# Cosine layer of a four-layer graph network: the mask summed into the dots on TensorE, one VectorE pass in place of two, and the steps at stage ends moved

## The chip, the cores and the metric

One core of one Trainium2 chip runs the whole network on eight graphs of 2048 nodes with 64 features each. The metric is the device time of one execution in microseconds (us). The engines are named as in the profile: PE (TensorE matmul), PEld (its weight loads), DVE (VectorE), ACT (ScalarE), POOL (GpSimd) and SP (SyncE, which issues the DMAs here).

## The reference

Four attention layers follow each other, each with a residual sum and a layer norm; `adj` is a 2048 x 2048 matrix of zeros and ones per graph. The change touches the last layer, cut here to what it computes:

```python
# layer 0 (NODES): softmax over a row of leaky_relu(src_i + dst_j), masked; elu; norm
# layer 1 (LINE): the same with a softmax over a column; elu
# layer 2 (ATTEND): 4 heads, scores = q k^T / 8, leaky_relu, masked, softmax over a row
def _L3_gnn_ref(x, adj, beta, bias):           # layer 3 (COSINE)
    norm2 = jnp.linalg.norm(x, ord=2, axis=2, keepdims=True)
    dots = jnp.einsum('bnd,bmd->bnm', x, x)
    denom = jnp.einsum('bni,bmi->bnm', norm2, norm2) + bias
    cos = beta * (dots / denom)
    mask = (1.0 - adj.astype(x.dtype)) * -1000000000.0
    P = jax.nn.softmax(cos + mask, axis=1)     # over a column
    return jnp.einsum('bnm,bmd->bnd', P, x)
x = _layernorm(x + _L3_gnn_ref(x, adj, beta, bias))
```

## The kernel before

The graphs are taken in four pairs. A pair passes through eight stages: NODES, LINE, ATTEND and COSINE, each for the first graph of the pair and then for the second. In NODES, LINE and COSINE a stage is 16 tiles of 128 rows or columns by 2048; in ATTEND it is 64 tiles (4 heads of 16). Every engine has one queue, written out in program order by hand: `tile` or `run` gives the order within a tile, and the engines meet only at semaphores.

A tile of the column layers (LINE and COSINE, `columns_tensor`, `columns_scalar`, `columns_vector`) goes as follows. In COSINE, PE multiplies a tile's features with those of all nodes into PSUM, 1024 columns at a time (`dots`, L1081); ACT makes the reciprocal of the product of the norms by Ln and Exp (`recip`, L1164 and L1167), two tiles ahead; DVE multiplies dots, minus beta and reciprocal (`times_recip`, L1223) out of PSUM; PE puts the transposed mask, by a product with an identity, into the same PSUM banks (`edges`, L1070); DVE adds the mask to the product and takes the running minimum (`add_mask`, L1239); ACT takes the exponential with its sum (`exp`, L1171); DVE normalises the values (L1205, L1210); PE multiplies (`product`, L1097). Two PSUM pairs of 1024 columns are used in turn, four items to a tile. LINE has no `dots`, `recip` and `times_recip`; its ACT makes the leaky scores (`leaky`, L1147) instead.

Beside the tiles of a stage the engines also take steps for its neighbours, at slots: half a tile each in the short stages, a tile in ATTEND. `finish_at` places the steps that end the stage before (residual, activation, layer norm: `finish_vector`, `finish_scalar`, with ACT and DVE alternating); `unit_at` places the units that make the operands of the stage after (`prepare_tensor` on PE, `prepare_out` on ACT or DVE). Each step waits for the one before it, and whatever stands behind it in its engine's queue waits too. At the end of a row layer (NODES, ATTEND) the last product is copied (`copy_product`, L877), folded with the layer's weights on PE (L775), copied (`copy_fold`, L886), turned back (L785) and summed (`mix`, L986), all ahead of the first exponential of the column layer that follows.

## Time and profile before

| | us |
|---|---|
| median of 3 runs (5765.07 to 5773.04) | 5765.84 |
| the profiled execution | 5769.29 |
| its span, first to last instruction | 5767.5 |
| PE busy | 5129.1 (89%) |
| ACT busy | 4636.9 (80%) |
| DVE busy | 4472.7 (78%) |

The busy shares are means over stages with different limits, so the stage tells more than the sum. 1.8 us of the profiled execution lie outside its span. The three runs differ by up to 0.14%.

### The profile page before, as it was taken

What the parts mean: (1) busy time and instruction counts of PE and PEld (TensorE: products, weight loads), DVE (VectorE), ACT (ScalarE), POOL (GpSimd) and SP (SyncE); (2) the same over time, 40 slices, a digit from 0 to 9 for tenths busy, and PEclk for the clock granted to TensorE, in tenths of its full rate; (3) what the DMA queues carried; (4) which work ended last, traced back from release to release, by engine and by line L of the source; (5) the groups of instructions that cost most, each with busy time, mean ns of one, the idle gap of its engine ahead of it and who ended that gap; (6) DMA issues with size and microseconds to landing.
All of it is one profiled execution on the core that took longest, in us unless ns stands there. A gap on an engine that the chain in (4) does not pass through costs nothing. (4 is left out here: it accounts for less than half of the span.)

```text
span 5767.5 us, 90091 instructions
## 1 busy us (share of the span) xinstructions
PE 5129.1 (89%) x36012; PEld 3012.5 (52%) x36012; DVE 4472.7 (78%) x7116; ACT 4636.9 (80%) x4911; POOL 24.1 (0%) x16
## 2 busy tenths in 40 slices
PE   6789999987778999998877899999887789999987
PEld 5446656543544665654354466565435446656542
DVE  6878777778877777777887777777788777787778
ACT  6778888878878888887887888887788778888777
POOL 0000000000000000000000000000000000000000
PEclk9989999999989999999998999999998899999999
DMA  4200000000410000000051000000005100000000
GB/s 153 94 1 1 1 1 1 1 1 23 158 69 1 1 1 1 1 1 1 23 175 52 1 1 1 1 1 1 1 23 183 44 1 1 1 1 1 1 1 8
DMA packets 55391, 149.16 MB, mean 26 GB/s; under 512 B 38208, under 2 KB 38592, under 8 KB 38592
## 3 DMA queue, kind: packets, MB, share of 16 engines
q1 hardware_dynamic: 54976, 143.41, 7.2%
q8 instruction: 287, 4.70, 0.3%
q14 instruction: 128, 1.05, 0.1%
HBM read 139.20 MB, written 4.19 MB: 25 GB/s over the span
## 5 line engine op out<-in xcount | busy, mean ns | idle before, releaser
L967 DVE COPY turned<-ps 128x512 f32<-128x512 f32 x1792 | 1139.3, 685 | 718.3 <-PE ps L749 715.9
L749 PE MATMUL ps<-ident,probs 128*128 128x128 f32 x10240 | 1328.0, 282 | 192.1 <-ACT probs L856 94.8
L749 PEld LDWEIGHTS ps<-ident,probs 128*128 128x128 f32 x10240 | 1117.1, 142 | 694.0 <-issue 392.9
L847 ACT ACTIVATE probs<-ps,head_bias 128x1024 f32<-128x1024 f32 x1024 | 1138.0, 1112 | 357.8 <-PE ps L723 347.8
L856 ACT ACTIVATE probs<-probs,lowest 128x2048 f32<-128x2048 f32 x640 | 1283.8, 2006 | 0.7 <-DVE lowest L945 0.6
L763 PE MATMUL ps<-turned,nodes 128*64 128x256 f32 x10240 | 1261.0, 389 | 4.1 <-ACT folded_in L877 2.2
L723 PE MATMUL ps<-feat_t,query 64*128 64x512 f32 x4096 | 1032.3, 615 | 4.0 <-DVE lowest L1239 2.6
L763 PEld LDWEIGHTS ps<-turned,nodes 128*64 128x64 f32 x10240 | 688.1, 138 | 398.4 <-issue 120.0
L955 DVE CUSTOM_DVE_ANT_0 probs<-probs,mask,lowest 128x1024 f32<-128x1024 f32 x512 | 657.7, 1285 | 76.1 <-DVE lowest L955 2.5
L868 ACT ACTIVATE turned<-ps 128x512 f32<-128x512 f32 x768 | 451.7, 601 | 232.1 <-PE ps L749 232.0
L955 DVE CUSTOM_DVE_ANT_0 probs<-probs,mask 128x1024 f32<-128x1024 f32 x512 | 622.5, 1216 | 5.3 <-ACT probs L847 5.3
L1097 PE MATMUL ps<-turned,v_norm 128*64 128x512 f32 x2048 | 552.4, 665 | 64.0 <-DVE v_norm L1210 56.2
L723 PEld LDWEIGHTS ps<-feat_t,query 64*128 64x128 f32 x4096 | 374.8, 188 | 441.4 <-issue 420.3
L1070 PE MATMUL ps<-ident_b,mask 128*128 128x128 fp8e5 x4096 | 328.8, 230 | 249.5 <-DVE turned L1223 186.6
L1171 ACT ACTIVATE turned<-turned,lowest 128x2048 f32<-128x2048 f32 x256 | 509.9, 1992 | 45.7 <-DVE lowest L1239 45.5
L1070 PEld LDWEIGHTS ps<-ident_b,mask 128*128 128x128 fp8e5 x4096 | 250.1, 103 | 484.5 <-DVE turned L1223 319.5
L1223 DVE SCALAR_TENSOR_TENSOR turned<-ps,less_beta,probs 128x1024 f32<-128x1024 f32 x256 | 317.0, 1279 | 98.2 <-PE ps L1081 97.3
L1239 DVE CUSTOM_DVE_ANT_0 turned<-ps,turned,lowest 128x1024 f32<-128x1024 f32 x256 | 328.7, 1284 | 38.2 <-DVE lowest L1239 1.5
L1239 DVE CUSTOM_DVE_ANT_0 turned<-ps,turned 128x1024 f32<-128x1024 f32 x256 | 311.5, 1217 | 9.0 <-PE ps L1070 8.4
L945 DVE CUSTOM_DVE_ANT_0 probs<-probs,mask 128x2048 f32<-128x2048 f32 x128 | 292.6, 2286 | 13.4 <-ACT probs L837 12.9
L1147 ACT ACTIVATE turned<-query,row_bias 128x2048 f32<-128x2048 f32 x128 | 255.2, 1994 | 53.4 <-PE ps L1097 43.1
L1097 PEld LDWEIGHTS ps<-turned,v_norm 128*64 128x64 f32 x2048 | 134.9, 146 | 274.5 <-issue 185.0
(134 smaller groups left out, 3753.7 us busy)
## 6 DMA issues: line engine op xcount, KB each, us to landing
adj_in<-in_adj SPq DMA_DIRECT2D x128, 1024.0 KB, 4.8
nodes<-in_x SPq DMA_DIRECT2D x8, 512.0 KB, 4.2
out<-tmp_a SPq DMA_DIRECT2D x8, 512.0 KB, 3.9
wv_sb<-in_wv SPq DMA_DIRECT2D x2, 64.0 KB, 2.2
probs<-in_wq_t SPq DMA_DIRECT2D x2, 64.0 KB, 2.3
probs<-in_wk_t SPq DMA_DIRECT2D x2, 64.0 KB, 2.4
probs<-in_bv SPq DMA_DIRECT2D x1, 128.0 KB, 3.2
w_sb<-in_w SPq DMA_DIRECT2D x2, 32.0 KB, 2.0
```

The costliest lines, as they stand in the source:

```text
L723: mm = pe.matmul(ps[:, S0 + col:S0 + col + BANK], query[rows, head % 2, t * P:(t + 1) * P], feat_t[rows, s, col:col + BANK], start=True, s ...
L749: mm = pe.transpose(ps[:, at + u * P:at + (u + 1) * P], probs[:, r.slot(n), j * P:(j + 1) * P], ident[:])
L763: mm = pe.matmul(ps[half:half + D, O0:O0 + 2 * P], nodes[:, s, j, :], turned[:, p % 2, j, :], start=(j < 2), stop=(j >= T - 2))
L847: act.activation(probs[:, r.slot(n), cols], ps[:, S0 + hf * HALF:S0 + (hf + 1) * HALF], ACT.Prelu, bias=head_bias[:, s, t, head:head + 1], ...
L856: act.activation(probs[:, r.slot(n), :], probs[:, r.slot(n), :], ACT.Exp, bias=lowest[:, n % SLOTS, 1:2], scale=-1.0, accum_out=denom[:, t ...
L868: act.activation(turned[:, p % 2, j0:j0 + size, (n % 2) * P:(n % 2 + 1) * P], ps[:, at:at + size * P].rearrange("p (a b) -> p a b", a=size ...
L955: dve.tensor_tensor_reduce(row, row, mask[:, s, t, hf * HALF:(hf + 1) * HALF], GROW, first, ALU.add, ALU.min, lowest[:, n % SLOTS, hf:hf + ...
L967: dve.tensor_copy(turned[:, p % 2, j0:j0 + size, (n % 2) * P:(n % 2 + 1) * P], ps[:, at:at + size * P].rearrange("p (a b) -> p a b", a=siz ...
L1070: mm = pe.matmul(ps[:, at + u * P:at + (u + 1) * P], mask_f[:, s, hf * 8 + u, t * P:(t + 1) * P], ident_b[:], start=(u % 4 == 0), stop=(u ...
L1097: mm = pe.matmul(ps[up * D:(up + 1) * D, C0 + bank * BANK:C0 + (bank + 1) * BANK], v_norm[:, n % GROUP, :], probs_t[:, n % GROUP, q * BANK ...
L1171: act.activation(probs_t[:, n % GROUP, :], probs_t[:, n % GROUP, :], ACT.Exp, bias=lowest[:, n % 2, 1:2], scale=-1.0, accum_out=denom[:, n ...
L1239: dve.tensor_tensor_reduce(dst, ps[:, at:at + HALF], dst, GROW, first, ALU.add, ALU.min, lowest[:, n % 2, hf:hf + 1]).then_inc(c_used, 1)
```

## The change

In COSINE one VectorE pass of two goes. Beta is multiplied into a copy of the transposed features (`scaled`), made by a second copy in `prepare_out`; `dots` multiplies that copy with the features; `edges` then adds the mask, times a negative identity, into the same PSUM sum. DVE takes product with the reciprocal and running maximum in one operation (`times_recip`), and a small operation negates the maximum (`less_highest`), for which ACT's `exp` waits. A PSUM pair now belongs to one half of a tile.

The end of a row layer (`tail`) now stands inside the first two tiles of the column layer; ACT starts that layer's first operations (`lead_next`) after its last evacuations; the slots of the finishing steps and of the units are written out in tables, several of them moved; ACT and PE wait for operands by groups of four tiles and no longer for all of a stage.

```diff
-        def finish_at(k):
-            return (0, 7, 0, 5, 1, 4, 0, 5)[k % PAIR]
...
+        FINISH_SLOTS = (
+            (0, 1, 1, 2, 2, 3, 4),
+            (7, 8, 8, 9, 10, 11, 12, 13, 14, 15, 16, 17, 18, 19, 20),
+            (3, 4, 5, 6, 7, 8, 9, 10, 11, 12, 13, 14, 15, 15, 15),
+            (5, 6, 6, 7, 8, 9, 10, 11, 12),
+            (1, 2, 3, 4, 5, 6, 7, 8, 9),
+            (6, 7, 8, 9, 10, 11, 12),
+            (3, 4, 5, 6, 7, 8, 9),
+            (8, 9, 10, 11, 12, 13, 14),
+        )
+        TURN_SLOTS = (1, None, None, 8, 4, None, None, 6)
...
+                if layer == COSINE and u < 4:
+                    if by_act:
+                        eng.activation(scaled[s][:, chunk], src, ACT.Identity, scale=beta_scale[:])
+                    else:
+                        eng.tensor_scalar(scaled[s][:, chunk], src, beta_scale[:], None, ALU.mult)
...
-                    mm = pe.matmul(ps[:, at + up * BANK:at + (up + 1) * BANK], feat_t[rows, s, t * P:(t + 1) * P],
-                                   feat_t[rows, s, col:col + BANK], start=True, stop=True)
-                mm.then_inc(c_dots, 1)
+                    pe.matmul(ps[:, at + up * BANK:at + (up + 1) * BANK], scaled[s][rows, t * P:(t + 1) * P],
+                              feat_t[rows, s, col:col + BANK], start=True, stop=False, skip_group_check=True)
...
+                eye = minus_ident_b if cosine else ident_b
...
-                dve.scalar_tensor_tensor(probs_t[:, n % GROUP, cols], ps[:, at:at + HALF], less_beta[:],
-                                         r.recip(n)[:, cols], ALU.mult, ALU.mult).then_inc(c_used, 1)
...
+                dve.tensor_tensor_reduce(probs_t[:, n % GROUP, cols], ps[:, at:at + HALF], r.recip(n)[:, cols],
+                                         GROW, first, ALU.mult, ALU.max, lowest[:, n % 2, hf:hf + 1]).then_inc(c_used, 1)
+
+            def less_highest(n):
+
+                dve.wait_ge(c_used, r.used(n, 1))
+                dve.tensor_scalar(lowest[:, n % 2, 2:3], lowest[:, n % 2, 1:2], -1.0, None,
+                                  ALU.mult).then_inc(c_highest, 1)
...
+            def tail(n):
+                if n == 0:
+                    copy_product(r.steps // 2 - 1)
+                else:
+                    copy_fold(r.steps // FOLD - 1)
...
                 if n == r.steps - 1:
                     copy_product(n // 2 - 1)
-                    lead_next(0)
...
                 exp(n + 1)
+                if n == r.steps - 1:
+                    lead_next(0)
```

The DVE queue in one tile of COSINE, before (`ISA` is the operation that the profile calls CUSTOM_DVE_ANT_0; the rows with 128x1 read its running minimum or maximum):

```order
L1223 SCALAR_TENSOR_TENSOR turned<-ps,less_beta,probs 128x1024 x2
L1239 ISA turned,lowest<-ps,turned 128x1024
L1239 ISA lowest 128x1
L1239 ISA turned,lowest<-ps,turned,lowest 128x1024
L1239 ISA lowest 128x1
L1205 RECIPROCAL inv<-denom 128x1
L1210 TENSOR_SCALAR v_norm<-nodes,inv 128x64
```

The same tile now (`probs` holds the reciprocal):

```order
L1288 ISA turned,lowest<-ps,probs 128x1024
L1288 ISA lowest 128x1
L1288 ISA turned,lowest<-ps,probs,lowest 128x1024
L1288 ISA lowest 128x1
L1294 TENSOR_SCALAR lowest<-lowest 128x1
L1252 RECIPROCAL inv<-denom 128x1
L1257 TENSOR_SCALAR v_norm<-nodes,inv 128x64
```

Two passes of 1024 columns are gone, and one operation on a single column is new.

The ACT queue where ATTEND ends and COSINE begins, before (`denom` is the exponential's sum):

```order
L856 ACTIVATE probs,denom<-probs,lowest 128x2048
L877 ACTIVATE folded_in<-ps 128x256
L1164 ACTIVATE probs<-query,cos_cols,norms 128x2048
L1167 ACTIVATE probs<-probs 128x2048
L868 ACTIVATE turned<-ps 128x4x128
L1164 ACTIVATE probs<-query,cos_cols,norms 128x2048
L1167 ACTIVATE probs<-probs 128x2048
L877 ACTIVATE folded_in<-ps 128x256
L886 ACTIVATE part<-ps 128x512
L1171 ACTIVATE turned,denom<-turned,lowest 128x2048
```

And now, at the same place:

```order
L884 ACTIVATE probs,denom<-probs,lowest 128x2048
L905 ACTIVATE folded_in<-ps 128x256
L896 ACTIVATE turned<-ps 128x4x128
L1204 ACTIVATE probs<-query,cos_cols,norms 128x2048
L1207 ACTIVATE probs<-probs 128x2048
L1204 ACTIVATE probs<-query,cos_cols,norms 128x2048
L1207 ACTIVATE probs<-probs 128x2048
L905 ACTIVATE folded_in<-ps 128x256
L1211 ACTIVATE turned,denom<-turned,lowest 128x2048
L914 ACTIVATE part<-ps 128x512
```

The last evacuation (L868, now L896) stands ahead of both reciprocals, and the copy of the fold (L886, now L914) behind the first exponential.

The PE queue at that place, before, from the last transposes of ATTEND to the second tile's products:

```order
L749 MATMUL ps<-ident,probs 128x128 x16
L1081 MATMUL ps<-feat_t 128x512 x4
L1070 MATMUL ps<-ident_b,mask 128x128 x16
L763 MATMUL ps<-turned,nodes 64x256 x16
L775 MATMUL ps<-folded_in,wv_sb 64x512 x2
L785 MATMUL ps<-ident,part 128x2x64 x4
L1081 MATMUL ps<-feat_t 128x512 x4
L1070 MATMUL ps<-ident_b,mask 128x128 x16
```

And now:

```order
L771 MATMUL ps<-ident,probs 128x128 x16
L1110 MATMUL ps<-feat_t,adj_in 128x512 x4
L1119 MATMUL ps<-minus_ident_b,mask 128x128 x16
L785 MATMUL ps<-turned,nodes 64x256 x16
L1110 MATMUL ps<-feat_t,adj_in 128x512 x4
L1119 MATMUL ps<-minus_ident_b,mask 128x128 x16
L797 MATMUL ps<-folded_in,wv_sb 64x512 x2
L1110 MATMUL ps<-feat_t,adj_in 128x512 x4
L1119 MATMUL ps<-minus_ident_b,mask 128x128 x16
L807 MATMUL ps<-ident,part 128x2x64 x4
```

The fold (L775, now L797) and the turning back (L785, now L807) stand behind the dots and masks of the next one and two tiles.

## Rows read from the trace of the kernel before

**Rows 1.** Busy time by stretch, second pair: NODES, LINE, ATTEND, COSINE.
```profile
core 0: us, PE busy (x) PEld busy (x) DVE busy (x) ACT busy (x) POOL busy (x), PEclk, DMA share, GB/s
1470.00:1698.00 228.00, 173.72 (x1319) 120.98 (x1320) 191.62 (x241) 179.61 (x204) 0.00 (x0) 0.92 0.41 143
...
1858.00:2650.00 792.00, 783.39 (x5470) 475.17 (x5470) 603.87 (x987) 651.21 (x773) 2.90 (x1) 1.00 0.00 1
...
2668.00:2902.00 234.00, 179.85 (x1180) 81.08 (x1180) 192.67 (x297) 193.68 (x142) 2.90 (x1) 0.97 0.06 19
```

**Rows 2.** Timeline of one tile of COSINE, pair two: start, duration, engine, line.
```profile
2787.10 1.99 PE L1081 MATMUL ps<-feat_t 64*128 64x512 f32 x8
...
2787.24 2.00 ACT L1171 ACTIVATE turned<-turned,lowest 128x2048 f32<-128x2048 f32 x1 [0.21 <-DVE lowest L1239]
...
2788.37 2.48 DVE L1223 SCALAR_TENSOR_TENSOR turned<-ps,less_beta,probs 128x1024 f32<-128x1024 f32 x2 [0.74 <-PE ps L1081]
...
2789.24 2.08 ACT L1164 ACTIVATE probs<-query,cos_cols,norms 128x2048 f32<-128x2048 f32 x1
...
2789.71 0.62 PE L1070 MATMUL ps<-ident_b,mask 128*128 128x128 fp8e5 x8 [0.63 <-DVE turned L1223]
2790.77 1.21 DVE L1239 CUSTOM_DVE_ANT_0 turned<-ps,turned 128x1024 f32<-128x1024 f32 x1
...
2791.35 1.91 ACT L1167 ACTIVATE probs<-probs 128x2048 f32<-128x2048 f32 x1
...
2791.45 1.94 PE L1097 MATMUL ps<-turned,v_norm 128*64 128x512 f32 x8
...
2792.13 1.28 DVE L1239 CUSTOM_DVE_ANT_0 turned<-ps,turned,lowest 128x1024 f32<-128x1024 f32 x1
...
2793.46 2.01 ACT L1171 ACTIVATE turned<-turned,lowest 128x2048 f32<-128x2048 f32 x1 [0.20 <-DVE lowest L1239]
```

**Rows 3.** ACT's exponentials in COSINE: pair two, then pair four.
```profile
L1171 ACT ACTIVATE turned<-turned,lowest x32: 1986/1993/2007, 2668.4 to 2899.9; 128x2048 f32<-128x2048 f32 x32
...
L1171 ACT ACTIVATE turned<-turned,lowest x32: 1985/2001/2005, 5528.6 to 5747.5; 128x2048 f32<-128x2048 f32 x32
```

**Rows 4.** ACT's waits in COSINE, pair two: us in total, times, longest.
```profile
ACT tmp_b L410 <- DVE tmp_a L390: 11.0, 2, 6.8
ACT turned L1171 <- DVE lowest L1239: 7.7, 12, 2.0
ACT feat_t L346 <- PE ps L309: 6.7, 4, 2.7
ACT query L346 <- PE ps L334: 6.4, 2, 4.8
...
ACT probs L837 <- DVE lowest L1239: 5.1, 1, 5.1
```

**Rows 5.** Timeline from ATTEND to COSINE, pair two, ACT and PE.
```profile
2647.27 2.00 ACT L856 ACTIVATE probs<-probs,lowest 128x2048 f32<-128x2048 f32 x1
...
2656.47 0.82 PE L749 MATMUL ps<-ident,probs 128*128 128x128 f32 x4 [3.43 <-ACT turned L868]
...
2662.62 3.67 PE L763 MATMUL ps<-turned,nodes 128*64 128x256 f32 x32
...
2666.34 0.39 ACT L877 ACTIVATE folded_in<-ps 128x256 f32<-128x256 f32 x1 [6.01 <-PE ps L763]
```

**Rows 6.** Timeline from NODES to LINE, pair two, ACT.
```profile
1692.79 0.60 ACT L886 ACTIVATE part<-ps 128x512 f32<-128x512 f32 x1 [1.18 <-PE ps L775]
1695.59 1.06 ACT L518 ACTIVATE tmp_b<-mixed 128x1024 f32<-128x1024 f32 x1 [2.20 <-DVE mixed L989]
```

**Rows 7.** ACT's waits in LINE, pair two: us in total, times, longest.
```profile
ACT tmp_b L410 <- DVE tmp_a L390: 11.9, 3, 6.6
...
ACT stat_a L413 <- DVE stat_b L395: 3.8, 2, 1.9
...
ACT turned L1147 <- DVE mixed L363: 2.5, 1, 2.5
```

More of the change, by code:

```diff
@@ L243, in unit_by_act @@
                 return False
-            return k < 0 or layer_of(k) in (NODES, COSINE) and u % 2 == 0
+            return u in UNITS_BY_ACT[k % PAIR]
         made_by_unit, out_by_unit = {}, {}
@@ L415, in norm_scalar, with finish_tensor @@
                 act.activation(stat_a[:], stat_a[:], ACT.Exp, scale=-0.5).then_inc(finished, 1)
-        def finish_tensor(pe, k, f, banks):
+        def finish_tensor(pe, k, banks):
             layer = layer_of(k)
-            if (layer, f) not in ((LINE, 3), (COSINE, 1)):
-                return
             turn = k // PAIR * 4 + (2 if layer == COSINE else 0) + k % 2
@@ L667, in table @@
                     if self.heads:
-                        if h - finish_at(k) == 3 and layer_of(k - 1) == LINE:
+                        if turn_here(k, h):
                             for bank in range(2):
                                 order.append((("folded", k, bank), (finished, finished_before(k - 1) + 4 + bank)))
-                        for u in units_at(k, h):
-                            order.append((("side", k, u), out_by_unit[k + 1, u]))
+                        for j, u in units_at(k, h):
+                            order.append((("side", k, u), out_by_unit[j, u]))
                     if self.quad_of(n) is not None:
@@ L682, in table @@
                 g = self.steps // FOLD - 1
-                order.append((("fold", g), (r_fold_out, self.g0 + g + 1)))
-                order.append((("back", g), (r_mixed, self.g0 + g + 1)))
+                for key, at in ((("fold", g), SIDE[0]), (("back", g), SIDE[1])):
+                    self.at[key], self.freed[key] = at, None
                 for g, (key, reader) in enumerate(order):
@@ L817, in tile @@
                 r.side(side_tensor, pe, n, 1)
-            return lead, run
+            return lead, run, tail
         def rows_scalar(act, r):
@@ L927, in tile @@
                 exp(n + 1)
+                if n == r.steps - 1:
+                    lead_next(0)
                 r.side(side_scalar, act, n, 1)
-            return leaky, run
+            return leaky, run, tail
         def rows_vector(dve, r):
@@ L1013, in tile @@
                 r.side(side_vector, dve, n, 1)
-            return lead, run
-        c_dots = sem("c_dots")
+            return lead, run, tail
+        c_highest = sem("c_highest")
         c_edges = sem("c_edges")
@@ L1128, in run @@
                 lead_next(1)
-            return lead, run
+            return lead, run, None
         def columns_scalar(act, r):
@@ L1192, in run @@
                     lead_next(1)
-            return (recip if cosine else leaky), run
+            return (recip if cosine else leaky), run, None
         def columns_vector(dve, r):
@@ L1247, in items @@
                     times_recip(n, 1)
-                add_mask(n, 0)
-                add_mask(n, 1)
+                    less_highest(n)
+                else:
+                    add_mask(n, 0)
+                    add_mask(n, 1)
             def lead(n):
@@ L1268, in run @@
                 lead_next(1)
-            return lead, run
+            return lead, run, None
         def first_operands_tensor(pe):
@@ L1296, in in_turn @@
                 made[0][0](n)
-            for i, (_, run) in enumerate(made):
-                run(made[i + 1][0] if i + 1 < len(made) else lambda n: None)
+            for i, (_, run, _) in enumerate(made):
+                run(made[i + 1][0] if i + 1 < len(made) else lambda n: None, made[i - 1][2])
         last = STAGES - 1
@@ L1339, in _ @@
                 in_turn(pe, rows_tensor, columns_tensor)
-                finish_tensor(pe, last, 1, lambda bank: bank * BANK)
+                finish_tensor(pe, last, lambda bank: bank * BANK)
             @block.scalar
```

205 lines of the change are left out of this document (112 added, 93 removed), and 8 rows, old and new, of the table UNIT_SLOTS.

## The prediction

> **What bounds the kernel now.** I first cut the span by layers, since the busy shares of the whole mix stages with different limits. In ATTEND, more than half of the time, PE is busy for 783.39 of 792 us at the full granted clock [rows 1]: nothing done on DVE or ACT pays there. In NODES DVE has most, 191.62 of 228 us. In COSINE no engine is full: ACT 193.68, DVE 192.67 and PE 179.85 of 234 us. Three engines at some 80% each mean that they wait for each other.
>
> Next, one tile of COSINE in order of time [rows 2]. From one exponential to the next it takes 6.22 us (2787.24 to 2793.46), in a stretch without side steps. ACT needs 2.00 + 2.08 + 1.91 = 5.99 us of it and waits 0.20 for the running minimum. DVE takes 2.48 + 1.21 + 1.28 = 4.97 us for its four passes, and between them it and PE hand the PSUM pairs to and fro: DVE stands 0.74 us until the dots are there, PE 0.63 us until DVE has read them and the mask may go into their place. The reader is to see a loop of PE and DVE that is about as long as ACT's own work, so that every side step on DVE or PE comes out on ACT.
>
> Whole layers show that. The 32 exponentials of the second pair start from 2668.4 to 2899.9, so 31 tiles take 231.5 us or 7.47 each, 1.25 above the quiet one [rows 3]. The list of waits says where: ACT stood 11.0 us for the layer norm's step on DVE, 7.7 for the minimum, 6.7 and 6.4 for operands that PE made late, 5.1 before the next pair's first tile: 36.9 us [rows 4].
>
> Last, the seams. Between the last exponential of ATTEND (2647.27) and the first of COSINE (2668.4) lie 21.1 us [rows 3, 5].
>
> **The change, part by part, for one pair.**
>
> *COSINE, steady.* Removed are DVE's two passes of 2.48 us; added is one operation on a single column, not in the trace: it costs between nothing and the 1.21 us of a pass over 1024 columns, and being one column of 1024 I take nothing. It lies on DVE, and even 1.21 would leave DVE below ACT. The remaining two passes keep form (PSUM and SBUF in, 1024 columns, running extreme), so I take 1.21 + 1.28 for them although they now multiply; at worst they cost twice as much and are where the four passes were. DVE then has some 2.5 us of passes in a tile of 6, and a side step of 2 to 3 us fits. PE does what it did: 1.99 for dots, 1.24 for the mask (twice 0.62) and 1.94 for the product, 5.17 us, but the mask no longer waits for DVE. ACT's 5.99 is now the longest. Quiet tiles gain only 0.2 us; the gain is that steps on DVE and PE no longer show.
>
> So I count from ACT: 231.5 - 36.9 = 194.6 us of work and small gaps. To it come the copy of the fold, which moves in (0.60 [rows 6]), and two second copies of the features on ACT, 1.2 by the same row, which also copies 128x512 out of PSUM. That makes 196.4. What waits remain? One for the fold, whose product stands behind the next tile's dots; one for the units that need DVE's diagonal; about 0.7 at the last tile, since a leaky pass follows the exponential without a reciprocal to cover DVE; and PE being late in the last tiles, where the next graph's operands press on its 0.8 us of slack per tile. I take 5 us of 36.9 (bounds 1 and 18): 201 us, a gain of 30. It holds for three pairs. The last pair prepares no next graph and took 218.9 us; from 201 go two leaky passes (4.0, taken like the exponential of the same size) and four copies (2.4), 194.6, a gain of 24. Sum 3 x 30 + 24 = **114**.
>
> *ATTEND to COSINE.* PE waited 3.43 us because ACT made a reciprocal before it emptied a bank [rows 5]; with the evacuation first that goes. The last transposes end at 2657.29 - 3.43 = 2653.9; dots and mask of the first tile take 1.99 + 1.24, the product, which before also stood behind DVE's pass, 3.67: it ends at 2660.8. ACT copies it in 0.39 and starts the first exponential at 2661.2 in place of 2668.4. The gain is 7.2 us. If dots and mask run at the lower clock, 3.2 us less. The fold, its copy, turning back and `mix` come behind, under the reciprocals of tile two; what would be late next is the finishing of ATTEND, which now starts at slot 3 and not 0. Four times 7.2: **29**.
>
> *NODES to LINE.* Behind the first exponential move the copy of the fold with its wait (0.60 + 1.18) and the first finishing pass, for which ACT waited on `mix` (1.06 + 2.20) [rows 6]: 5.0 us. Four times: **20**.
>
> *Inside LINE.* ACT waits 11.9 + 3.8 us for finishing steps on DVE [rows 7], because a DVE step at a tile's second slot and an ACT step at the next tile's first slot are neighbours in time, while the other way round a leaky pass and an exponential of ACT lie between, 4.0 us by the exponential's row [rows 2]. The new tables shift the finishing of the first LINE graph so that both ACT steps (longest waits 6.6 and 1.9) come the good way round; of these 8.5 us I leave 1.0, since DVE may still be the later one: 7.5. That of NODES keeps one bad pair and packs its last three steps into one slot, so the other 7.2 us I leave as they are. The wait of 2.5 us for all twelve operands of a graph becomes one for four tiles. Of these 10.0 us, the fold's copy and `mix` bring back 1.0. Four times 9: **36** (bounds 0 and 14).
>
> *NODES, ATTEND, SP.* Moving steps takes no work off DVE, which NODES hangs on: 0, within 4 us per pair either way. In ATTEND the second copies of the scaled features keep a PSUM bank longer, four times, each between nothing and the 1.21 us of a DVE pass of twice the columns; it is one ring that the transposes also use: of up to 4.8 us I take 1 per pair, **-4** in all. SP waits for the first COSINE graph before it loads the next pair's first two blocks of `adj`; sixteen tiles, some 100 us, then still lie ahead of their use, and the queue behind it holds only a store: nothing.
>
> *Sum.* 114 + 29 + 20 + 36 - 4 = 195. The profiled execution took 5769.29 us (span 5767.5 and 1.8 around it), so 5574; it stood 3.5 above the median of the runs, which makes **5570 us**.
>
> **A rule against it.** In COSINE ACT is the busiest, 193.68 against DVE's 192.67 of 234 us [rows 1], and the change takes nothing from ACT. The Trainium skill, Perfetto Trace Analysis, section Identifying the Most-Contended Engine, says to improve the engine with the highest occupancy in its regime first. By the rule a cut on DVE would give nothing and the sum would be 81; by the waits, where ACT stands 36.9 us mostly for DVE and PE, it is 195.
>
> **Rivals.**
> 1. *PE takes DVE's place.* With 5.17 us of work in a tile of 6, PE is late wherever it makes units, and half of the waits stay: 13 us more per layer, 52 in all, 5622. For it: 13.1 us of ACT's waits are for PE already [rows 4]. Against: PE's own waits for DVE go. 13%.
> 2. *The moved steps give nothing.* Inside LINE 0 in place of 36, and NODES 3 us worse each: 5618, or 5638 if the seam to LINE also only moves its wait. DVE in NODES has 36 us of air in 228, so a late step shows. 12%.
> 3. *ACT bound, COSINE stays.* ACT's waits return as others; the seams and LINE alone give 81: 5685. Against it stands that the waits name DVE. 3%.
> 4. *More.* LINE gains 14 per pair, the waits in COSINE fall to 1 and NODES gains 4 per pair: 20 + 16 + 16 more, 5518. 6%.
> 5. *Slower: PE's clock.* Granted clock is 0.97 in COSINE now [rows 1]. If the new order left PE at the lower level (1.2 GHz) a tile would need 2 x 5.17 = 10.3 us against 7.47. Between 6.2 and 10.3 the loss begins once PE spends about half of COSINE there, since the seams also have to be given back; all of it there is 32 x 2.9 x 4 = 370 us, 6060 with the other gains. For it: PE idles at both seams. 4%. The Trainium skill, TensorE: Matmul & The Clock Gate, section HAM oscillation, says that idle gaps between bursts of matmuls bring the clock down to half; the row of 0.97 shows that it hardly happens here yet.
>
> No change within 0.2% (about what a measurement of this kernel can tell) needs the seams to be eaten up as well: 2%.
>
> **How the numbers follow.** My forecast has 60%: 5570, on its own 5535 to 5610 by the bounds of COSINE and LINE. Rivals 1 and 2 end at 5638, rival 4 at 5518; with a margin below, where NODES and the waits could give more, the range is 5500 to 5645. It leaves out rivals 3 and 5, the case of no change and some of rival 4. Faster 60 + 13 + 12 + 3 + 6 = 94%, same 2%, slower 4%.
>
> **What would show it.** In COSINE the exponentials should lie 6.0 us apart in quiet tiles and the layer take about 201 us; DVE's busy time there should fall by about 79 us (64 passes of 1.24) and its wait for the dots become one for the reciprocal; PE's waits for DVE before the mask should be gone. The seam to COSINE should be about 14 us, that to LINE 5 us shorter. In LINE the ACT wait of 6.6 us should be gone. NODES and ATTEND should stay within 3 us. I am wrong if PE or a new wait for `less_highest` holds the exponentials above 6.5 us, or if NODES grows by what LINE loses.

## The result, and the profile after

The changed kernel takes 5540.38 us (median of four runs, 5532.2 to 5547.07); the kernel before, run beside it, 5766.86. The ratio is 0.9605, with a 95% interval of 0.9588 to 0.9621. The prediction was 5570. The profiled execution of the changed kernel is the fastest of the four, 5532.2 us against the 5769.29 of before: 237 us less, where the sum of the prediction had 195. The medians differ by 226.

The page's busy times by engine (us, share of the span, instructions): DVE has lost 268.6 us, ACT 4.3, PE 67.1.

```profile
PE 5062.0 (92%) x36012; PEld 2975.8 (54%) x36012; DVE 4204.1 (76%) x7013; ACT 4632.6 (84%) x4919; POOL 24.1 (0%) x16
```

The window of COSINE in the second pair, columns as in [rows 1]:

```profile
2584.00:2784.00 200.00, 177.31 (x1188) 79.25 (x1188) 125.32 (x271) 194.39 (x146) 2.90 (x1) 0.96 0.07 22
```

In COSINE DVE falls from 192.67 to 125.32 us and ACT fills 194.39 of 200 us: the three equal engines of [rows 1] have become one full one. The timeline of one quiet tile of COSINE (a tile without side steps), to set beside [rows 2]:

```profile
2694.46 1.99 ACT L1211 ACTIVATE turned<-turned,lowest 128x2048 f32<-128x2048 f32 x1
2694.59 1.23 DVE L1288 CUSTOM_DVE_ANT_0 turned<-ps,probs 128x1024 f32<-128x1024 f32 x1 [1.53 <-ACT probs L1207]
2695.86 1.28 DVE L1288 CUSTOM_DVE_ANT_0 turned<-ps,probs,lowest 128x1024 f32<-128x1024 f32 x1
...
2696.45 2.08 ACT L1204 ACTIVATE probs<-query,cos_cols,norms 128x2048 f32<-128x2048 f32 x1
2697.18 0.15 DVE L1294 TENSOR_SCALAR lowest<-lowest 128x1 f32<-128x1 f32 x1
...
2698.56 1.91 ACT L1207 ACTIVATE probs<-probs 128x2048 f32<-128x2048 f32 x1
...
2700.37 1.99 ACT L1211 ACTIVATE turned<-turned,lowest 128x2048 f32<-128x2048 f32 x1
```

ACT's three passes stand back to back, 5.91 us from one exponential to the next, and no wait is noted on them. It is DVE that waits now, 1.53 us for the reciprocal. The multiplying pass costs the 1.23 and 1.28 us of the adding one, the new small operation 0.15.

The exponentials of COSINE, pairs two and four, as in [rows 3]: 196.4 and 190.7 us from first to last, against 231.5 and 218.9.

```profile
L1211 ACT ACTIVATE turned<-turned,lowest x32: 1986/1987/2002, 2584.8 to 2781.2; 128x2048 f32<-128x2048 f32 x32
```
```profile
L1211 ACT ACTIVATE turned<-turned,lowest x32: 1986/1987/2001, 5318.8 to 5509.5; 128x2048 f32<-128x2048 f32 x32
```

ACT's waits in that layer, pair two, against [rows 4]. These three are all that is left:

```profile
ACT query L371 <- PE ps L354: 2.8, 2, 1.7
ACT part L914 <- PE ps L797: 1.1, 1, 1.1
ACT probs L865 <- DVE lowest L1288: 0.7, 1, 0.7
```

The seam from ATTEND to COSINE (timeline, PE and ACT), against [rows 5]: PE's transposes no longer wait, the last product ends at 2584.05 (2580.38 and 3.67), its copy stands at 2584.58, and the first exponential follows at once. From the last exponential of ATTEND, 14.3 us in place of 21.1.

```profile
2570.55 2.00 ACT L884 ACTIVATE probs<-probs,lowest 128x2048 f32<-128x2048 f32 x1
...
2575.53 2.00 PE L771 MATMUL ps<-ident,probs 128*128 128x128 f32 x16
...
2580.38 3.67 PE L785 MATMUL ps<-turned,nodes 128*64 128x256 f32 x32
...
2584.58 0.37 ACT L905 ACTIVATE folded_in<-ps 128x256 f32<-128x256 f32 x1
2584.84 1.99 ACT L1211 ACTIVATE turned<-turned,lowest 128x2048 f32<-128x2048 f32 x1
```

The seam from NODES to LINE (timeline, ACT), against [rows 6]: the copy of the fold (L914) stands behind the first exponential, and the finishing pass is not there yet. 11.8 us in place of 17.4.

```profile
1617.70 1.99 ACT L884 ACTIVATE probs<-probs,lowest 128x2048 f32<-128x2048 f32 x1
...
1629.53 1.99 ACT L1211 ACTIVATE turned<-turned,lowest 128x2048 f32<-128x2048 f32 x1
...
1631.51 0.58 ACT L914 ACTIVATE part<-ps 128x512 f32<-128x512 f32 x1
```

ACT's waits for the layer norm in LINE, pair two, against [rows 7], went from 11.9 to 8.7 us only:

```profile
ACT tmp_b L435 <- DVE tmp_a L415: 8.7, 3, 7.6
```

The layer's two halves (first to 17th exponential, 17th to last) went opposite ways. These are their windows before and then after, columns as in [rows 1], and ACT's step of the layer norm in the second half before and after, with its wait in brackets:

```profile
1698.44:1778.97 80.53, 63.30 (x478) 31.93 (x480) 66.90 (x133) 66.71 (x56) 0.00 (x0) 0.88 0.00 1
1778.97:1856.25 77.28, 62.50 (x452) 31.95 (x448) 56.34 (x113) 57.47 (x48) 0.00 (x0) 0.87 0.00 1
```
```profile
1629.53:1714.55 85.02, 65.28 (x492) 33.64 (x492) 70.24 (x138) 68.16 (x59) 0.00 (x0) 0.88 0.00 1
1714.55:1783.78 69.23, 58.98 (x452) 30.11 (x448) 55.82 (x111) 57.49 (x49) 0.00 (x0) 0.93 0.00 1
```
```profile
1807.19 1.06 ACT L410 ACTIVATE tmp_b<-tmp_a 128x1024 f32<-128x1024 f32 x1 [6.58 <-DVE tmp_a L390]
```
```profile
1735.12 1.06 ACT L435 ACTIVATE tmp_b<-tmp_a 128x1024 f32<-128x1024 f32 x1 [0.63 <-DVE tmp_a L415]
```

The long wait of the second half is gone, and that half is 8 us shorter. The first half, where NODES' second graph is finished, is 4.5 us longer; there ACT waits 7.6 us for a mean, at a step that had cost it 2.2.

Where the 237 us came from, by segment, in the two profiled executions. A layer is counted from its first exponential to its last, a seam from the last of one layer to the first of the next; sums are over the four pairs.

| segment | before, pair two | after, pair two | sum | predicted |
|---|---|---|---|---|
| COSINE | 231.5 | 196.3 | -132.2 | -114 |
| seam to COSINE | 21.1 | 14.3 | -27.5 | -29 |
| seam to LINE | 17.4 | 11.8 | -22.3 | -20 |
| LINE | 157.8 | 154.2 | -14.5 | -36 |
| NODES | 208.8 | 203.2 | -22.2 | 0 |
| ATTEND | 782.3 | 778.1 | -18.5 | +4 |

The rest is 0.7 us less ahead of the first exponential and 0.9 more behind the last.

### The profile page after: what moved, and what is told of

Same layout as the page of the kernel before. It is cut to its first block and busy times, and to the rows that moved or that the text cites. A ratio compares the mean times of both kernels' runs of the same rounds, so it can differ in the third digit from the quotient of the medians.

```text
span 5530.4 us, 89943 instructions
## 1 busy us (share of the span) xinstructions
PE 5062.0 (92%) x36012; PEld 2975.8 (54%) x36012; DVE 4204.1 (76%) x7013; ACT 4632.6 (84%) x4919; POOL 24.1 (0%) x16
## 5 line engine op out<-in xcount | busy, mean ns | idle before, releaser
L785 PE MATMUL ps<-turned,nodes 128*64 128x256 f32 x10240 | 1261.2, 389 | 0.0
L785 PEld LDWEIGHTS ps<-turned,nodes 128*64 128x64 f32 x10240 | 687.7, 138 | 395.3 <-issue 118.9
L988 DVE CUSTOM_DVE_ANT_0 probs<-probs,mask,lowest 128x1024 f32<-128x1024 f32 x512 | 657.8, 1285 | 76.4 <-DVE lowest L988 3.0
L896 ACT ACTIVATE turned<-ps 128x512 f32<-128x512 f32 x768 | 452.7, 602 | 213.5 <-PE ps L771 213.4
L1133 PE MATMUL ps<-turned,v_norm 128*64 128x512 f32 x2048 | 531.5, 643 | 44.8 <-DVE v_norm L1257 31.8
L1288 DVE CUSTOM_DVE_ANT_0 turned<-ps,probs 128x1024 f32<-128x1024 f32 x128 | 156.7, 1224 | 239.4 <-ACT probs L1207 166.3
L1204 ACT ACTIVATE probs<-query,cos_cols,norms 128x2048 f32<-128x2048 f32 x128 | 266.3, 2080 | 0.0
L865 ACT ACTIVATE probs<-query,row_bias 128x2048 f32<-128x2048 f32 x128 | 256.7, 2009 | 4.0 <-DVE lowest L1288 2.2
L1207 ACT ACTIVATE probs<-probs 128x2048 f32<-128x2048 f32 x128 | 244.5, 1910 | 4.1
L1119 PE MATMUL ps<-ident_b,mask 128*128 128x128 fp8e5 x2048 | 159.3, 229 | 68.1 <-DVE lowest L1270 67.5
```

The costliest lines, as they stand in the source:

```text
L785: mm = pe.matmul(ps[half:half + D, O0:O0 + 2 * P], nodes[:, s, j, :], turned[:, p % 2, j, :], start=(j < 2), stop=(j >= T - 2))
L896: act.activation(turned[:, p % 2, j0:j0 + size, (n % 2) * P:(n % 2 + 1) * P], ps[:, at:at + size * P].rearrange("p (a b) -> p a b", a=size ...
L988: dve.tensor_tensor_reduce(row, row, mask[:, s, t, hf * HALF:(hf + 1) * HALF], GROW, first, ALU.add, ALU.min, lowest[:, n % SLOTS, hf:hf + ...
L1133: mm = pe.matmul(ps[up * D:(up + 1) * D, C0 + bank * BANK:C0 + (bank + 1) * BANK], v_norm[:, n % GROUP, :], probs_t[:, n % GROUP, q * BANK ...
L1204: act.activation(dst, query[:, s, :], ACT.Ln, bias=cos_cols[:, 1:2], scale=norms[:, s, t:t + 1]).then_inc(c_ln, 1)
L1207: act.activation(dst, dst, ACT.Exp, scale=-1.0).then_inc(c_recip, 1)
```

## The experiments

The table has all runs: medians of four runs (five in the last), and the same segments in pair two of each profile. The ratios are to the kernel before on the same chip.

| run | us | ratio, 95% | NODES | seam | LINE | ATTEND | seam | COSINE |
|---|---|---|---|---|---|---|---|---|
| changed kernel | 5540.4 | 0.9605 (0.9588, 0.9621) | 203.2 | 11.8 | 154.2 | 778.1 | 14.3 | 196.3 |
| e1 old tables | 5592.1 | 0.9690 (0.9675, 0.9704) | 205.5 | 11.8 | 159.4 | 784.2 | 13.5 | 197.3 |
| e2 old tails | 5567.4 | 0.9645 (0.9631, 0.9660) | 206.9 | 14.1 | 150.4 | 782.5 | 20.8 | 194.6 |
| e3 one pass alone | 5636.7 | 0.9767 (0.9750, 0.9783) | 207.7 | 17.4 | 154.4 | 784.1 | 18.5 | 200.1 |
| e4 LINE spread | 5547.0 | 0.9606 (0.9590, 0.9623) | 203.3 | 11.8 | 151.6 | 782.7 | 14.3 | 196.9 |
| e5 pass twice | 5590.7 | 0.9693 (0.9679, 0.9707) | 203.8 | 11.8 | 154.0 | 780.9 | 14.3 | 207.4 |
| e6 no logarithm | 5482.6 | 0.9503 (0.9489, 0.9517) | 204.9 | 11.8 | 154.3 | 778.0 | 13.8 | 181.4 |
| e7 GpSimd, both graphs | 5558.2 | 0.9636 (0.9620, 0.9652) | 207.1 | 11.8 | 151.0 | 781.1 | 14.3 | 196.1 |
| e8 reciprocals early | 5573.5 | 0.9659 (0.9645, 0.9673) | 204.6 | 12.3 | 153.1 | 778.1 | 19.1 | 197.5 |
| e9 GpSimd in LINE | 5543.0 | 0.9603 (0.9589, 0.9618) | 203.3 | 11.8 | 151.4 | 781.0 | 14.3 | 196.1 |
| e10 COSINE units on DVE | 5531.7 | 0.9585 (0.9569, 0.9601) | 203.3 | 11.8 | 153.9 | 778.1 | 14.3 | 193.2 |
| e11 LINE units on ACT | 5554.3 | 0.9627 (0.9613, 0.9642) | 203.3 | 11.8 | 158.0 | 781.5 | 14.6 | 196.0 |
| e12 e9 and e10 | 5528.2 | 0.9579 (0.9566, 0.9592) | 203.2 | 11.8 | 151.2 | 781.3 | 14.3 | 193.0 |

In NODES and ATTEND this table must be read with care: in kernels that share those layers' tables ATTEND lies anywhere between 776.4 and 782.7 us and NODES, in pairs two to four, between 203.2 and 209.0, pair by pair within one execution. PE's clock goes with it: in e4 pair two has 203.3 us of NODES at a granted clock of 0.94, pair three 207.3 at 0.88. The last section looks at ATTEND. COSINE, the seams and LINE as a whole mostly repeat within 1 us wherever nothing in them was changed (LINE's 152.7 in pair three of the changed kernel is an exception); LINE's halves do not.

### e1, e2, e3: the parts apart

```diff
e1 (two of the rows)
-            (7, 8, 8, 9, 10, 11, 12, 13, 14, 15, 16, 17, 18, 19, 20),
+            (7, 8, 9, 10, 11, 12, 13, 14, 15, 16, 17, 18, 19, 20, 21),
...
-            (17, 19, 21, 23, 51, 53, 61, 62),
+            (16, 18, 20, 22, 50, 52, 54, 56),
e2 (PE's queue; DVE's and ACT's in the same way)
                 product(r.steps // 2 - 1, range(0, 16))
+                tail(0)
+                tail(1)
```

e3 is both together, with all rows of the tables as they were; the waits by four tiles stay.

> The changed kernel with the slots of before for finishing steps and units, save the two rows that must stay behind the moved tail (finishing of NODES and of ATTEND in the next layer) and the units of the second LINE graph. Theory 1, the tables carry what NODES and ATTEND gained and part of LINE and COSINE: ATTEND takes 4.2 us per pair more again, NODES 5, LINE 3, COSINE 4, in all some 16 x 4 = 65 us, 5605 us. Theory 2, those gains come from the waits by four tiles and the tables do nothing: 5540 us, every layer within 1 us.

> The changed kernel with the end of a row layer and ACT's first reciprocals where they stood before; tables and the one pass stay. Theory 1, the seams are real gain: each seam to COSINE grows by 6.9 us and each to LINE by 5.6, COSINE and LINE shrink by about 1 us each as the fold leaves them: 4 x 10.5 = 42 us, 5582 us. Theory 2, the wait only changes place and the layers take it back: less than 12 us, 5550 us.

> Only the one pass in COSINE (and the waits by four tiles) of the change: tables, tails and the order of ACT's reciprocals are those of before. Theory 1, the pass on DVE carries COSINE's gain and the tables only a few us of it: COSINE 200 us (196 and the 4 of the tables), so 31 us less than before, 4 x 30 = 120 us below before, 5647 us. Theory 2, the finishing steps and units at their old slots still hold ACT: COSINE 215 us, 5705 us.

e1 came out at 52 us over the changed kernel, with LINE 5.1, ATTEND 6.2 and COSINE 1.0 us longer in pair two: theory 1, with LINE and ATTEND giving back more and COSINE less than I had put. LINE's 5.1 lie in its second half, where the waits of 6.57 and 1.93 us for the layer norm are back. NODES' 2.3 prove nothing, since kernels with the new tables take 203.2 to 209.0 there themselves. e2 was 27 us over it, not 42. The seam to COSINE gave back its 6.6 us, but the one to LINE only 2.3, and LINE's first half became 2.1 to 2.6 us shorter: at that seam moving the tail gains about what it costs inside LINE. The other 3.3 us of the seam go with the finishing step at slot 3 and not 0, which e2 keeps and e3 takes back.

e3 stands at 5636.7, 10 us below theory 1 and 68 below theory 2. The one pass alone brings COSINE from 231.5 to 200.1 us, 31.4 of the 35.2, and 116 us over the four pairs: tables and tails are worth only 4 us there.

### e5 and e6: what bounds COSINE now

```diff
e5
+                if hf == 1:
+                    dve.tensor_tensor_reduce(probs_t[:, n % GROUP, cols], ps[:, at:at + HALF], r.recip(n)[:, cols],
+                                             GROW, first, ALU.mult, ALU.max, lowest[:, n % 2, 3:4]).then_inc(c_again, 1)
+                    dve.wait_ge(c_again, r.l0 + n + 1)
e6
-                act.activation(dst, query[:, s, :], ACT.Ln, bias=cos_cols[:, 1:2],
-                               scale=norms[:, s, t:t + 1]).then_inc(c_ln, 1)
-                act.wait_ge(c_ln, r.l0 + n + 1)
-                act.activation(dst, dst, ACT.Exp, scale=-1.0).then_inc(c_recip, 1)
+                act.activation(dst, query[:, s, :], ACT.Exp, scale=-SHRINK).then_inc(c_recip, 1)
```

> In COSINE VectorE makes the second half's pass twice (the same values again, 1.28 us more per tile, 32 tiles and 4 layers, 164 us of work). Theory 1, ACT is the bound and DVE has air: quiet tiles stay at 5.91 us, only tiles with a side step on DVE grow, COSINE grows by at most 8 us per layer, 5570 us at most. Theory 2, DVE's passes still set the tile: each tile 1.28 us more, 41 us per layer, 5700 us.

> COSINE leaves out the logarithm: the reciprocal is one exponential of the query row, so ACT has 4.0 us of passes per tile in place of 6.0; the values differ. Theory 1, ACT is the bound of the layer: quiet tiles fall to PE's 5.2 us (dots, mask and product) and the layer from 196 to about 172 us, 4 x 23 = 92 us, 5450 us. Theory 2, PE or DVE holds the tile: the layer stays within 5 us.

With the pass twice, quiet tiles stay at 5.91 us from exponential to exponential; 41 us of added DVE work per layer cost 9.6 to 11.1. They fall on the tiles with side steps, a little above the 8 I had allowed. So theory 1: a pass on DVE is no longer what a tile lasts. Without the logarithm a quiet tile falls to 4.78 us and the layer to 181.4: ACT was the bound, but 15 us come off (20 in the last pair) and not 24. The timeline of e6 shows what holds it then:

```profile
2662.32 2.00 ACT L1208 ACTIVATE turned<-turned,lowest 128x2048 f32<-128x2048 f32 x1 [0.89 <-DVE lowest L1291]
...
2663.52 1.07 PE L1119 MATMUL ps<-minus_ident_b,mask 128*128 128x128 fp8e5 x16
2664.32 1.22 DVE L1285 CUSTOM_DVE_ANT_0 turned<-ps,probs 128x1024 f32<-128x1024 f32 x1 [1.60 <-PE ps L1119]
...
2664.52 1.94 PE L1133 MATMUL ps<-turned,v_norm 128*64 128x512 f32 x8
...
2666.39 1.99 PE L1110 MATMUL ps<-feat_t,probs 64*128 64x512 f32 x8
...
2667.10 2.00 ACT L1208 ACTIVATE turned<-turned,lowest 128x2048 f32<-128x2048 f32 x1 [0.89 <-DVE lowest L1291]
```

ACT waits for DVE, DVE waits for PE's mask, and PE (which here reads the second graph's `scaled` from `probs`) goes from mask to product to dots without a pause: it is busy for all of the 11 us from 2656 to 2667. So PE sits next behind ACT, as theory 1 had it, with 1.1 us of air per quiet tile (5.91 less 4.78). The layer stays above 172 us because the tiles with side steps still wait.

### e4, e7, e9, e11: what holds LINE

The wait of 7.6 us in LINE's first half, on the timeline of the changed kernel:

```profile
1660.49 1.22 DVE L475 TENSOR_TENSOR tmp_a<-tmp_a,gamma_row 128x1024 f32<-128x1024 f32 x1
...
1668.62 1.22 DVE L415 TENSOR_TENSOR tmp_a<-tmp_a,stat_a 128x1024 f32<-128x1024 f32 x1
...
1669.88 1.06 ACT L435 ACTIVATE tmp_b<-tmp_a 128x1024 f32<-128x1024 f32 x1 [7.60 <-DVE tmp_a L415]
```

DVE makes five finishing passes between 1660.5 and 1669.8, with its own tiles' passes in between, and ACT's square stands in ACT's queue ahead of the next leaky pass. Of the 5 us from 1660 to 1665 DVE is busy for 4.82, of the next 5 for 4.68, while ACT has 0.12 in those. DVE is full there, though over the whole first half it is busy for 70.24 of 85.02 us. Whether the wait is a matter of DVE's load or of neighbouring slots, e4 was to tell.

```diff
e4
-            (3, 4, 5, 6, 7, 8, 9, 10, 11, 12, 13, 14, 15, 15, 15),
+            (3, 4, 5, 6, 7, 8, 9, 10, 11, 11, 12, 13, 14, 15, 16),
e7: for both graphs of NODES; e9: for the second alone
+        def residual_pool(pool, k):
...
+            pool.tensor_tensor(tmp_a[:], tmp_a[:], gamma_row[:].unsqueeze(1).to_broadcast([P, T, D]),
+                               ALU.mult).then_inc(finished, 1)
...
-            (3, 4, 5, 6, 7, 8, 9, 10, 11, 12, 13, 14, 15, 15, 15),
+            (3, 4, 5, 6, 7, 8, 9, 10, 10, 10, 13, 15, 16, 17, 18),
e11
-        UNITS_BY_ACT = ((0, 2, 4, 6), (0, 2, 4, 6), (), (), (0,), (), (0, 2, 4, 6), (0, 2, 4, 6))
+        UNITS_BY_ACT = ((0, 2, 4, 6), (0, 2, 4, 6), (0, 2, 4, 6), (), (0,), (), (0, 2, 4, 6), (0, 2, 4, 6))
```

> The changed kernel with the finishing of the second NODES graph in LINE spread otherwise: two steps of VectorE share a slot in tile 5, so that ScalarE's square comes a slot after its mean and no three steps share the last. Theory 1, ACT's wait of 7.6 us for that mean is a matter of the neighbouring slots and goes: LINE 154 to 147 us, 4 x 7 = 28 us, 5512 us. Theory 2, DVE has no air in the first half of LINE and the wait comes back elsewhere: LINE within 3 us, 5530 to 5545 us.

> In the finishing of NODES the three passes that multiply with gamma, add beta and add the graph's own features (3.7 us on DVE per graph, two graphs per pair) go to GpSimd, which is idle; in LINE the later finishing steps and the units move back by one to three slots for it. Theory 1, LINE's first half and NODES hang on DVE's work and not on the places of the steps: LINE 4 to 6 us and NODES 3 us shorter per pair, 4 x 8 = 32 us, 5508 us. Theory 2, the places of the steps or the chain's length decide, or GpSimd is too slow: NODES and LINE within 2 us or longer.

> As the run before with GpSimd, but only for the second graph of NODES, whose finishing lies in LINE; that of the first stays on DVE. Theory 1, LINE's first half hangs on DVE's work: LINE 151 us again, 3.2 us less per pair, and NODES back at 203, since there the chain had waited for GpSimd's 8.5 us: 5540 - 13 = 5527 us. Theory 2, what LINE gains NODES or ATTEND loses whatever the chain: 5540 us or more.

> In LINE four of the twelve units of the second graph go from DVE to ACT (2.7 us of DVE's work, 2.4 us on ACT). Theory 1, DVE is the bound of LINE's first half: LINE 2 us shorter per pair, 5532 us. Theory 2, ACT is as full as DVE and takes its place: LINE 0 to 3 us longer per pair, 5540 to 5552 us.

LINE as a whole does not tell these runs apart, its halves do (us, pairs one to four):

| run | first half | second half |
|---|---|---|
| before | 80.5, 80.5, 80.5, 80.7 | 75.6, 77.3, 77.3, 77.4 |
| e3 one pass alone | 78.9, 78.9, 78.9, 78.9 | 76.4, 75.6, 76.1, 77.1 |
| e2 old tails | 82.6, 82.9, 82.5, 83.0 | 69.0, 67.5, 69.3, 67.4 |
| changed kernel | 85.1, 85.0, 85.1, 85.0 | 69.0, 69.2, 67.7, 69.1 |
| e4 | 82.8, 84.1, 84.1, 84.1 | 70.5, 67.5, 70.9, 70.8 |
| e7 | 83.5, 83.6, 83.7, 83.6 | 67.4, 67.4, 67.3, 67.6 |
| e9 | 83.6, 83.7, 83.9, 82.7 | 67.3, 67.6, 67.5, 69.0 |
| e11 | 87.5, 87.5, 87.5, 87.7 | 70.5, 70.5, 67.3, 70.6 |

None of e4, e7, e9 and e11 changes a step of the second half. Much of what varies there is one step, from the 27th exponential to the 28th, which takes 8.9 or 10.6 us in one and the same kernel (last section). With the tables of the changed kernel the first half varies too: some pairs of e5, e6 and e10 have 87.0 to 87.2 in place of 85.0.

e4: LINE stays within 3 us, as theory 2 said, 0.4 us less in sum over the four pairs. In its first half the wait for the mean fell from 7.6 to 4.7 us in pair two, so neighbouring slots do count, but the half became only 0.9 us shorter in pairs two to four (2.4 in pair one). One place where the rest went is 35 us further on, where ACT waits 5.9 us for PE's products in place of 2.5. The windows there, e4 and then the changed kernel, show PE's granted clock at 0.66 and at 1.00:

```profile
1695.00:1705.00 10.00, 9.19 (x58) 5.95 (x59) 5.89 (x17) 4.13 (x4) 0.00 (x0) 0.66 0.01 2
```
```profile
1695.00:1705.00 10.00, 9.42 (x81) 5.82 (x77) 8.65 (x21) 7.51 (x7) 0.00 (x0) 1.00 0.01 2
```

So e4 does not show that DVE's load holds this half. e7 and e9 take 3.7 us per pair of finishing off DVE in LINE, and LINE becomes 3.2 and 2.9 us shorter in pair two; but only 1.3 to 1.4 us of that lie in the first half, where the work was. The rest is the step that takes 8.9 or 10.6 us. Both also move later finishing steps and units, by up to three slots, and no run has these slots without GpSimd: how much of the gain is work and how much places is not shown. GpSimd needs about twice as long for a pass, as a group of e9 shows (busy us, mean ns of one; a DVE pass takes 1.22 us):

```profile
L321 POOL TENSOR_TENSOR tmp_a<-tmp_a,gamma_row 128x1024 f32<-128x1024 f32 x4 | 9.5, 2364 | 1511.0 <-DVE tmp_a L441 1511.0
```

e7 takes 207.1 us in NODES in pair two, 3.8 more than the changed kernel; part of that can be the clock, as above. Its timeline there shows what GpSimd costs, with up to 4.27 us for a pass:

```profile
1568.78 3.23 POOL L324 TENSOR_TENSOR tmp_a<-tmp_a,beta_row 128x1024 f32<-128x1024 f32 x1
1569.70 4.46 DVE L980 CUSTOM_DVE_ANT_0 probs<-probs,mask 128x2048 f32<-128x2048 f32 x1
1572.09 4.27 POOL L327 TENSOR_TENSOR tmp_a<-nodes,tmp_a 128x1024 f32<-128x1024 f32 x1
1576.39 1.22 DVE L423 TENSOR_REDUCE stat_a<-tmp_a 128x16 f32<-128x1024 f32 x1 [2.22 <-POOL tmp_a L327]
```

DVE, which has the next tiles' passes behind that step, waits 2.22 us for GpSimd at a slot that was set for a DVE chain; and where both run, both are slow. DVE's mask pass, of 4.46 us here, has a median of 2.285 over the layer (this line's instructions in e7, min, median and max in ns):

```profile
L980 DVE CUSTOM_DVE_ANT_0 probs<-probs,mask x32: 2282/2285/4460, 1414.3 to 1618.3; 128x2048 f32<-128x2048 f32 x32
```

In LINE, where DVE's mask pass reads one operand from PSUM, it keeps its 1.21 to 1.28 us and GpSimd's passes take 2.36 us each. The Trainium skill, SBUF — State Buffer, section Who interferes with whom, says that a DVE instruction with two inputs in SBUF contends with a GpSimd instruction that reads SBUF, and that one with at most one such input does not, outside DVE's 2-port modes. The mask passes agree. One small operation is slow in LINE too: the one that normalises the values, with one tensor input, takes 0.25 us elsewhere and 2.16 to 2.19 beside GpSimd, in each of the twelve places in e7, e9 and e12. In e9:

```profile
1659.54 2.17 DVE L1269 TENSOR_SCALAR v_norm<-mixed,inv 128x64 f32<-128x64 f32 x1
```

That gives 1.9 of the 3.7 us back; no row shows in which mode it ran. e9 has NODES at 203.3 and 203.2 again in pairs two and three. Its median, 5543.0, is nevertheless no better than that of the changed kernel: 9.7 us that LINE gives over the four pairs are of the size of what NODES and ATTEND vary by. e11: theory 2, and somewhat more than it said, 3.7 us longer in pair two. The first half is 2.4 us longer in every pair, as much as ACT has been given, so ACT has no air for it there either.

### e8: which part of the seam to COSINE

```diff
                     copy_product(n // 2 - 1)
+                    lead_next(0)
...
                 exp(n + 1)
-                if n == r.steps - 1:
-                    lead_next(0)
```

> Only ACT's first operations of the next layer (two reciprocals before COSINE, a leaky pass before LINE) stand again ahead of the last evacuations; the tails stay in the column layer. Theory 1, PE's wait of 3.43 us for the bank is one half of the seam and comes back alone: the seam to COSINE grows from 14.3 to 17.7, the one to LINE by 2, 4 x 5.4 = 22 us, 5562 us. Theory 2, the tail that stood there was all of the gain: both seams within 1 us, 5540 us.

The seam grew by 4.8 us, the layer behind it by 1.2; the one to LINE by 0.5. The wait of [rows 5] is back to the hundredth, behind an evacuation that follows ACT's reciprocal (L1206, 1.91 us from 2588.88):

```profile
2590.70 0.58 ACT L896 ACTIVATE turned<-ps 128x512 f32<-128x512 f32 x1
...
2591.33 0.79 PE L771 MATMUL ps<-ident,probs 128*128 128x128 f32 x4 [3.43 <-ACT turned L896]
```

So the order of ACT's reciprocals carries most of this seam's gain, more than the 3.43 us of the wait, and the tail some 1.8 (6.6 in e2, less 4.8).

### e10 and e12: a version below both

```diff
e10
-        UNITS_BY_ACT = ((0, 2, 4, 6), (0, 2, 4, 6), (), (), (0,), (), (0, 2, 4, 6), (0, 2, 4, 6))
+        UNITS_BY_ACT = ((0, 2, 4, 6), (0, 2, 4, 6), (), (), (0,), (), (), ())
```

> In COSINE the copies of the units (features, scaled features, query rows and the next graphs' operands) that ACT made go to DVE: 6.1 us of ACT's work per layer in the first three pairs, 3.7 in the last. Theory 1, ACT is the bound and DVE has air: COSINE 190 us in place of 196, 193 in place... of the last pair's 190.7 some 187, in all 22 us, 5518 us. Theory 2, with 3 us of DVE work per unit behind its passes PE's next dots wait and the layer stays within 2 us.

> The two edits that shortened a layer together: GpSimd adds the residual for the second NODES graph, and the units made in COSINE are copied by DVE. Theory 1, they lie in different layers and add: LINE 151 us (2.9 less), COSINE 193 us (3 less, 1.5 in the last pair), 4 x 2.9 + 10.5 = 22 us below the changed kernel, 5518 us. Theory 2, what the layers save is lost again where PE's clock falls in NODES and ATTEND: 5530 to 5545 us.

e10 shortened COSINE by 3.1 us in pair two and 1.5 in the last, about half of what ACT's copies take: ACT waits 4.7 us for the maximum on two tiles that it had not waited on before, so DVE is late with its passes there. Theory 1 has the direction, theory 2 the rest. In e12 both edits keep their gain: LINE 151.2 and COSINE 193.0 in pair two. The median is 5528.2 us (5524.24 to 5531.11), below all four runs of the changed kernel; the intervals of the two ratios, 0.9566 to 0.9592 and 0.9588 to 0.9621, overlap by 0.0004, so that e12 is faster than the changed kernel is likely and not certain. The 22 us expected were 12 by the medians.

## Why the prediction was right, and where it was not

**COSINE (114 predicted, 132 measured).** The mechanism is shown: ACT is the bound (e5, e6), DVE's side steps fit into its air, and the one pass alone, with the waits by four tiles that e3 keeps, makes 31.4 of 35.2 us. The term was mis-sized in its base. I took 231.5 - 36.9 = 194.6 us as ACT's work and small gaps, and added 1.8. The same window of both kernels, before and then after, gives ACT's busy time over it:

```profile
2668.40:2899.90 231.50, 179.85 (x1180) 81.08 (x1180) 191.95 (x296) 191.18 (x139) 2.90 (x1) 0.97 0.05 16
```
```profile
2584.84:2781.16 196.32, 175.01 (x1180) 78.63 (x1178) 123.83 (x268) 190.71 (x142) 2.90 (x1) 0.96 0.06 18
```

ACT was idle for 231.5 - 191.18 = 40.3 us, so 3.4 us of waits too small for the five rows that I added up stood in the base. The copies that moved in are there, 1.3 us for the features and 0.6 for the fold, and yet ACT's busy time stayed where it was: where nothing waits, its records overlap by 0.1 us (2698.56 and 1.91 make 2700.47, and the exponential stands at 2700.37). The waits that I left standing, 5 us, were 4.6 by the rows above and 5.6 with the small gaps. DVE's busy time fell by 68 us and not 79, among other things because the operation on one column, taken as nothing, takes 4.8 us per layer. PE's waits for DVE ahead of the mask, 46.6 us before, are gone; 13.6 us are left ahead of the dots.

The Trainium skill, Perfetto Trace Analysis, section Identifying the Most-Contended Engine, says to optimize the engine with the highest occupancy first. The prediction took that to mean that a cut on DVE gives nothing, which the Trainium skill does not say there; read so, it is off by the 116 us of e3, because ACT, the busiest, was not full and waited for the others. Now that ACT is at 190.7 of 196.3 us, e6 agrees with the rule.

**Seams (29 and 20; 27.5 and 22.3).** Right in size. For COSINE the cause is the one given (e8, e2). For LINE the split is the one given, too: 3.3 of the 5.6 us go with the later finishing step (3.26 in the sum) and 2.3 with the tail and the order (1.78 in the sum).

**LINE (36; 14.5).** This term failed in the layer's first half and came true in the second. There the waits of 6.58 and 1.93 us that the shifted steps were to save went to 0.63 and nothing, for 1.0 in the sum, and e1 brings them back with the old slots. What failed is "the fold's copy and `mix` bring back 1.0", and with it "the other 7.2 us I leave as they are". In pair two the first finishing pass and its wait for `mix` came in with 3.2 us and the fold's copy with 0.6; NODES' layer norm waits 10.0 us and not 7.2; ACT waits 2.1 us more for PE's products. The wait of 2.5 for twelve operands and one of 1.6 for the minimum are gone, and the half is 4.5 us longer. The runs split it: in all four pairs the waits by four tiles take 1.7 us off the first half (e3), and tables and tails together put 6.2 on it (e3 to the changed kernel, 78.9 to 85.1). The seam to LINE has gained 5.5 us by the same edits. So that seam gained nothing in sum: its waits came back in the first half of the layer, the second case of rival 2, and what LINE gained is its second half.

**NODES (0; 22).** I had read only that DVE has most work there. ACT's waits for units in that layer, which I did not look up, went from 5.3 to 2.2 us for the features and from 2.5 to 1.3 for the query rows. How much of the rest is the tables and how much the clock the runs do not settle: the profiled execution has 203.2 or 203.3 in pairs two to four at a granted clock of 0.94, the kernel before 208.8 in pair two at 0.92, and with the new tables NODES takes up to 209.0.

**ATTEND (+4; -18.5).** The term had the right sign for the second copies and the wrong size: outside two tiles that vary (last section; with the old slots the second of them lies one tile earlier) the layer took 758.8 us before, 759.2 in e3 (0.43 us more, at one tile) and 756.2 with the new tables. So the copies cost 0.4 per pair, not 1, and the slots gain 3.0, which I had not costed: 1.0 at the tile of one finishing step, the rest at those of moved units; no run moved them singly. Of the 237 - 195 = 42 us by which the profiled execution beats the sum, some 30 lie in NODES (22.2) and in what these counts do not explain in ATTEND (18.5 less 2.6 x 4). They are not explained by the prediction, and part of them varies between executions.

**The rivals.** PE did not take DVE's place: ACT waits 3.9 us for it in COSINE, though e6 shows it only 1.1 us per tile behind ACT. PE's clock there stayed at 0.96 (0.97 before). That the sum of 195 comes near the 226 of the medians is in part luck: LINE fell short by 21.5 us, and NODES and ATTEND, forecast at 0 and 4 us longer, made up for it twice over.

## What to carry to other kernels

When several engines are each at some 80% in a stage, look at one tile in order of time: the loop between them may be the limit, and a pass taken out of it is worth all the side steps that then fit. When you move a step out of a seam, look for it where it lands: here 5.5 us left the seam to LINE and 6.2 came into the layer's first half. Compare halves and single tiles and not only layers: the sum of LINE hid a gain of 8 us and a loss of 4.5, and made a step that varies look like the gain of an edit. And build a base from busy time, not from the span less the largest waits.
